# Two cross attentions over 77 context keys: queries and keys packed without padding, scores as fp32r products, row sums out of the value product, division after a transpose

## The edit

A strip of 32 partitions now holds two heads of 16 without padding. The keys are kept twice, once with the odd and once with the even heads of each strip zeroed (`keep`), and the maximum takes a row of the head that is zeroed, where a third copy of the keys (`km`) has ones. Queries and keys are split into a high and a low fp32r part, and each score product becomes three fp32r products. The two middle quarters of `vs` hold ones, so the value product delivers the row sums as well, and the product with `ones` is gone; each pass writes its own half of `psO`. The result is copied, transposed to tokens (`turn_values`), multiplied by the inverse sums there, and transposed back (`turn_back`). The maxima are transposed into a bank of their own, items have two banks in place of three, and all filler matmuls are gone but those ahead of the first query transpose. VectorE issues `shift(n + 1)` ahead of `row_max(n + 2, 0)` as before, and `spread` after both. Column loads of the key norm's weights become broadcasts with a mask and a sum. The diff is cut to its core.

```diff
@@ -116,10 +116,11 @@
     NST = 4
     N = B * NST
     RX = 6
-    NF = 3
+    NF = 2
     CT = 5
     KB = B * CTX
     CHUNK = KB // 2
+    WIDE = CTX + 1
     LASTROWS = KB - (CT - 1) * P
 
     def rows_of(i):
...
-        qs = sb("qs", [P, 2, NST, S])
-        keys = sb("keys", [P, NST, KB])
+        keep = sb("keep", [P, 2])
+        one = sb("one", [P, 2])
+        others = sb("others", [P, 2])
+        qh = sb("qh", [P, 2, 2, S], F32R)
+        ql = sb("ql", [P, 2, 2, S], F32R)
+        shifted = sb("shifted", [P, 2, S], F32R)
+        kh = sb("kh", [P, 2, 2, KB + 2], F32R)
+        kl = sb("kl", [P, 2, 2, KB + 2], F32R)
+        km = sb("km", [P, 2, 2, KB + 2], F32R)
...
-            FRONT = [(("cT", 0), 0), (("cT", 1), 0), (("cT", 2), 0), (("xT",), 0)]
-            for st in range(NST):
-                FRONT += [(("kT", st, 0), 0), (("qT", st), 0)] + [(("v", 0), 0)] * (st == 1)
-        FIRST = {(("kT",), 0): 0, (("q", 0), 1): 1} if rope else {(("qT", 0), 0): 0, (("kT", 1, 0), 0): 1}
+            FRONT = [(("cT", 0), 0), (("cT", 1), 0), (("cT", 2), 0), (("xT",), 0), (("kT", 0, 0), 0), (("qT", 0), 0),
+                     (("kT", 1, 0), 0), (("v", 0), 0), (("qT", 1), 0)]
+            FIRST = {(("qT", 0), 0): 0, (("kT", 1, 0), 0): 1}
...
                 items = {(0, 0): [(("xT",), b + 1)],
-                         (1, 0): ([(("kT", b, 1), 0)] if b < 4 else []) + ([(("v", b // 2 + 1), 0)] if b % 2 else []),
+                         (0, 1): [(("qT", 0), b + 1)],
+                         (1, 0): ([(("kT", b, 1), 0)] if b < 2 else []) + ([(("v", b // 2 + 1), 0)] if b % 2 else []),
+                         (1, 1): [(("qT", 1), b + 1)],
                          (2, 0): [(("out", 0), b - 1)],
-                         (3, 0): [(("out", 1), b - 1)],
-                         (st, 1): [(("qT", st), b + 1)]}.get(at, [])
...
+            def mark_keys(what, b):
+
+                if rope:
+                    pool.wait_ge(k_low, b + 1)
+                else:
+                    wait_taken(pool, what, b)
+                o, at = key_columns(what, b)
+                for par in range(2):
+                    last = pool.tensor_scalar(km[:, o, par, at], kl[:, o, par, at], one[:, par:par + 1], None, ALU.add)
+                last.then_inc(k_marked, 1)
...
-                if at >= NF and ORDER[at - NF][0][0] == "top":
-                    pe.wait_ge(q_shifted, ORDER[at - NF][1] + 1)
-                elif at >= NF:
+                if at >= NF:
...
-                    st, at = what[1], slice(what[2] * CHUNK, (what[2] + 1) * CHUNK)
-                    last = terms(ps[:, 0:CHUNK], [(lambda a, c=c: wqk[:, a, c, 1, st, :, :].rearrange("p j e -> p (j e)"),
+                    o, at = what[1], slice(what[2] * CHUNK, (what[2] + 1) * CHUNK)
+                    last = terms(ps[:, 0:CHUNK], [(lambda a, c=c: wqk[:, a, c, 1, o * P:(o + 1) * P],
                                                    lambda a, c=c: cT[:, a, c, at]) for c in range(KD)])
...
+            def turn_top(n):
+
+                pe.wait_ge(s_max[0], n + 1)
+                pe.wait_ge(s_max[1], n + 1)
+                for t in range(TT):
+                    last = pe.transpose(psT[:, t * P:(t + 1) * P], top[:, n % 2, t, :], ident[:])
+                last.then_inc(top_ready, 1)
+
+            def turn_values(o):
+
+                pe.wait_ge(o_copied, o + 1)
+                for r in range(2):
+                    for t in range(TT):
+                        at = slice(r * S + t * P, r * S + (t + 1) * P)
+                        last = pe.transpose(psO[:, at], oE[:, at], ident[:])
+                last.then_inc(o_turned, 1)
+
+            def turn_back(o):
+
+                pe.wait_ge(o_norm, o + 1)
+                for t in range(TT):
+                    last = pe.transpose(psO[:, S + t * P:S + (t + 1) * P],
+                                        oM[:, 4 * t:4 * t + 4, :, :].rearrange("p j r d -> p (j r d)"), ident[:])
+                last.then_inc(o_back, 1)
+
             def scores_wait(n, pair):
                 b, st = divmod(n, NST)
-                if rope:
-                    for i in range(min(((b + 1) * CTX - 1) // P, CT - 1) + 1):
-                        wait_taken(pe, ("kT",), i)
-                    wait_taken(pe, ("qT", st // 2), b)
-                else:
-                    wait_taken(pe, ("kT", st, b // 4), 0)
-                    wait_taken(pe, ("qT", st), b)
+                if n == 0:
+                    pe.wait_ge(k_blank, 3)
+                wait_keys(pe, b, st)
+                wait_taken(pe, ("qT",) if rope else ("qT", st // 2), b)
                 if n + pair:
                     pe.wait_ge(s_max[1 - pair], n + pair)
 
             def scores_part(n, pair, t):
                 b, st = divmod(n, NST)
-                for j in (2 * pair, 2 * pair + 1):
-                    r = slice(32 * j, 32 * j + 32)
-                    last = pe.matmul(psS[:, j % 2, (TT * pair + t) * CTX:(TT * pair + t + 1) * CTX],
-                                     qs[r, b % 2, st, t * P:(t + 1) * P], keys[r, st, columns(b)], start=True, stop=True)
+                o, par = divmod(st, 2)
+                for k in range(3):
+                    for j in (2 * pair, 2 * pair + 1):
+                        r = slice(32 * j, 32 * j + 32)
+                        last = pe.matmul(psS[:, j % 2, (TT * pair + t) * WIDE:(TT * pair + t + 1) * WIDE],
+                                         (qh, ql, qh)[k][r, b % 2, o, t * P:(t + 1) * P],
+                                         (kh, kh, kl)[k][r, o, par, columns(b)], start=(k == 0), stop=(k == 2))
                 return last
 
             def turned_wait(n, half):
+                b, st = divmod(n, NST)
                 if half == 0:
                     pe.wait_ge(q_shifted, n + 1)
+                    pe.wait_ge(k_marked, keys_needed(b, st))
                 if n or half:
                     pe.wait_ge(p_exp, 2 * n + half)
 
             def turned_part(n, half):
                 b, st = divmod(n, NST)
-                for jj in range(2):
-                    r = slice(64 * half + 32 * jj, 64 * half + 32 * jj + 32)
-                    last = pe.matmul(psK[0:CTX, jj, 0:S], keys[r, st, columns(b)], qs[r, b % 2, st, :], start=True, stop=True)
+                o, par = divmod(st, 2)
+                for k in range(3):
+                    for jj in range(2):
+                        r = slice(64 * half + 32 * jj, 64 * half + 32 * jj + 32)
+                        moving = (qh[r, b % 2, o, :], ql[r, b % 2, o, :], shifted[r, n % 2, :])[k]
+                        last = pe.matmul(psK[0:WIDE, jj, 0:S], (kh, kh, km)[k][r, o, par, columns(b)], moving,
+                                         start=(k == 0), stop=(k == 2))
                 return last
 
             def scores(n, pair):
@@ -622,48 +660,45 @@
                     scores_part(m, pair, 1).then_inc(s_ready[pair], 1)
 
             def values(n):
+
                 b, st = divmod(n, NST)
-                par = st % 2
+                par, o = n % 2, n // 2
                 pe.wait_ge(p_exp, 2 * n + 2)
-                if par == 0 and n >= 2:
-                    pe.wait_ge(o_norm, n // 2)
+                if o:
+                    pe.wait_ge(o_low if par else o_norm, o)
+                if n == 0:
+                    pe.wait_ge(zeroed, 2)
                 wait_taken(pe, ("v", b // 2), 0)
                 for j in range(4):
-                    pe.matmul(psO[32 * j:32 * j + 32, 0:S],
-                              vs[0:CTX, b, 4 * (st // 2) + j, 2 * par:2 * par + 2, :].rearrange("p a e -> p (a e)"),
-                              pT[0:CTX, n % 2, j, :], start=(par == 0), stop=False)
-
-            def row_sums(n):
-                par = n % 2
-                if n == 0:
-                    pe.wait_ge(zeroed, 5)
-                for j in range(4):
-                    last = pe.matmul(psO[32 * j:32 * j + 32, S:2 * S], ones[0:CTX, par, :, :].rearrange("p a e -> p (a e)"),
-                                     pT[0:CTX, n % 2, j, :], start=False, stop=(par == 1))
-                last.then_inc(r_ready, 1)
+                    last = pe.matmul(psO[32 * j:32 * j + 32, par * S:(par + 1) * S],
+                                     vs[0:CTX, b, 4 * (st // 2) + j, 2 * par:2 * par + 2, :].rearrange("p a e -> p (a e)"),
+                                     pT[0:CTX, n % 2, j, :], start=True, stop=True)
+                last.then_inc(v_done, 1)
 
             for what, b in FRONT:
-                item(what, b, 6 if rope and (what, b) == (("qT", 0), 0) else 0)
+                item(what, b, 6 if rope and what == ("qT",) else 0)
                 if (what, b) in FIRST:
                     scores(0, FIRST[what, b])
-            item(("top",), 0)
+            turn_top(0)
             scores(1, 0)
             for n in range(N):
-                st = n % NST
                 turned_beside_scores(n, 0)
                 for what, b in slot(n, 0):
```

(142 more changed lines are left out.)

205 lines of the change are left out of this document (90 added, 115 removed).

## The computation

```python
def _L0_xattn_ref(x, y, q_w, q_b, kv_w, kv_b, qn_w, qn_b, kn_w, kn_b, out_w, out_b):
    EPS = 1e-06
    b, s1, c = x.shape                     # 8, 256, 256
    _, s2, _ = y.shape                     # 77
    H = 16
    hd = c // H                            # 16
    scale = hd ** (-0.5)
    q = (x @ q_w.T + q_b).reshape(b, s1, H, hd).transpose(0, 2, 1, 3)
    kv = (y @ kv_w.T + kv_b).reshape(b, s2, 2, H, hd).transpose(2, 0, 3, 1, 4)
    k, v = (kv[0], kv[1])
    q = _layernorm(q, qn_w, qn_b)          # over the 16 of a head
    k = _layernorm(k, kn_w, kn_b)
    q = _apply_rope(q) * scale
    attn = jnp.einsum('bhqd,bhkd->bhqk', q, k)
    attn = jax.nn.softmax(attn, axis=-1)
    o = jnp.einsum('bhqk,bhkd->bhqd', attn, v)
    o = o.transpose(0, 2, 1, 3).reshape(b, s1, c)
    return o @ out_w.T + out_b

x = _layernorm(x + _L0_xattn_ref(x, ctx_1024, ...), axis=-1)
```

## Where the time went without the edit

| what | value |
|---|---|
| median of 3 runs | 2093.05 us |
| profiled execution | 2091.24 us, its span 2089.5 us |
| PE busy | 1797.5 us (86%), 15668 instructions |
| DVE busy | 1179.3 us (56%) |
| ACT busy | 1003.7 us (48%) |
| POOL busy | 745.4 us (36%) |
| granted TensorE clock, mean | 0.929 of full speed |

### Its profile

The page is one execution under the profiler, slowest core; times in us unless marked ns, Lnnn a source line. Parts: engine busy times, 40 slices in busy tenths (PEclk is TensorE's granted clock), DMA queues, the critical chain, the costliest instruction groups (busy, mean ns, idle before and its releaser), DMA issues. The chain is left out here.

```text
span 2089.5 us, 41893 instructions
## 1 busy us (share of the span) xinstructions
PE 1797.5 (86%) x15668; PEld 1422.0 (68%) x15668; DVE 1179.3 (56%) x3027; ACT 1003.7 (48%) x2376; POOL 745.4 (36%) x680
## 2 busy tenths in 40 slices
PE   6888875999759999769999999599959996999994
PEld 5677764666449888646777776466647775788883
DVE  3656664575455545435555555456548772457774
ACT  5656552444234545345455445244436662356663
POOL 2434343776314242323333333211124452334443
PEclk9999997998669999979999999899869996999997
DMA  2000002000054342430000000201010415723334
GB/s 67 12 12 22 12 12 74 1 22 22 27 211 120 123 131 71 140 119 2 11 12 12 11 12 6 71 2 32 17 54 17 134 37 173 263 83 53 53 52 101
DMA packets 97871, 125.52 MB, mean 60 GB/s; under 512 B 8554, under 2 KB 84794, under 8 KB 97642
## 3 DMA queue, kind: packets, MB, share of 16 engines
q1 hardware_dynamic: 84378, 105.07, 15.3%
q0 software_dynamic: 13296, 17.77, 5.0%
HBM read 85.02 MB, written 39.89 MB: 60 GB/s over the span
## 5 line engine op out<-in xcount | busy, mean ns | idle before, releaser
L1876 POOL TENSOR_TENSOR L1a_probs<-L1a_probs,L1a_rinv 128x1024 f32<-128x1024 f32 x64 | 121.3, 1895 | 269.0 <-DVE L1a_rinv L2191 269.0
L1873 POOL TENSOR_TENSOR L0a_probs<-L0a_probs,L0a_rinv 128x256 f32<-128x256 f32 (+1 forms) x128 | 103.2, 827 | 186.7 <-DVE L0a_rinv L2191 186.7
L2183 DVE CUSTOM_DVE_ANT_0 L1a_sbias<-L1a_psS,L1a_bias 128x256 f32<-128x256 f32 x256 | 93.3, 421 | 108.2 <-PE L1a_psS L1984 108.2
L2136 ACT ACTIVATE L1a_probs<-L1a_sbias,L1a_nmx 128x256 f32<-128x256 f32 x256 | 126.5, 498 | 46.7 <-DVE L1a_nmx L2183 46.7
L2863 POOL DMA_INDIRECT moe_sums<-moe_y,moe_xg x39 | 83.2, 2133 | 134.9 <-DVE moe_y L3162 122.9
L2447 POOL DMA_INDIRECT ec_sums<-ec_yk,ec_token_at x32 | 59.0, 1845 | 190.6 <-ACT ec_yk L2568 185.7
L2136 ACT ACTIVATE L0a_probs<-L0a_sbias,L0a_nmx 128x128 f32<-128x128 f32 (+1 forms) x256 | 112.8, 443 | 28.9 <-DVE L0a_nmx L2183 28.9
L2633 DVE TENSOR_TENSOR ec_h<-ec_sg,ec_psU 128x512 f32<-128x512 f32 x64 | 43.9, 687 | 120.1 <-ACT ec_sg L2555 120.1
L2941 PE MATMUL moe_psY<-moe_wts,moe_hT 128*128 (+1 forms) x440 | 104.0, 379 | 0.8 <-ACT moe_hT L3008 0.8
L2480 PE MATMUL ec_psG<-ec_xs,ec_wt 128*128 128x512 f32 x384 | 99.4, 395 | 2.1 <-issue 2.1
L2183 DVE CUSTOM_DVE_ANT_0 L0a_sbias<-L0a_psS,L0a_later 128x128 f32<-128x128 f32 (+1 forms) x256 | 76.2, 354 | 42.9 <-PE L0a_psS L1981 42.5
(11 more groups left out here) (533 smaller groups left out, 5064.9 us busy)
## 6 DMA issues: line engine op xcount, KB each, us to landing
shelf<-in_L_ffn_w_gate SPq DMA_DIRECT2D x8, 1024.0 KB, 9.3
shelf<-in_L_ffn_w_up SPq DMA_DIRECT2D x8, 1024.0 KB, 13.0
ec_wd<-in_L_ffn_w_down SPq DMA_DIRECT2D x8, 1024.0 KB, 6.2
moe_rows<-blank SPq DMA_DIRECT2D x1, 5070.0 KB, 19.7
moe_xg<-moe_rows SPq DMA_DIRECT2D x39, 130.0 KB, 2.1
moe_wts<-in_L_ffn_e_gate SPq DMA_DIRECT2D x8, 512.0 KB, 10.1
moe_wts<-in_L_ffn_e_up SPq DMA_DIRECT2D x8, 512.0 KB, 9.8
moe_wts<-in_L_ffn_e_down SPq DMA_DIRECT2D x8, 512.0 KB, 10.1
```

The source lines that it names most:

```text
L1873: last = pool.tensor_tensor(v, v, bcast(rinv[:, r, :, t], 2, KEYS[t]), ALU.mult)
L1876: last = pool.tensor_tensor(v, v, bcast(rinv[:, r, :, :].rearrange("p h t -> p (h t)"), 2, S), ALU.mult)
L2136: ins = act.activation(probs[:, r, j, at], sbias[:, g % 2, j, at], ACT.Exp, bias=nmx[:, r, j, t:t + 1], scale=-1.0, accum_out=sums[:, r, j ...
L2183: last = dve.tensor_tensor_reduce(out=sbias[:, g % 2, j, at], in0=psS[:, slot + j, at], in1=added, scale=-1.0, scalar=LARGE, op0=ALU.add, ...
```

## Expected

TensorE was taken to bound both 77-key stages. Net 63 us less work, minus 31 us of returned waits, preparation roughly cancelling, gave 32 us less: 2061 us, range 2033 to 2088, with 82% for faster by over 0.5%.

## Timing with the edit

The kernel now needs 3.4% more time.

The kernel after took 2169.48 us, the median of 10 runs (2151.92 to 2183.78), against 2096.77 us before (10 runs on the same chips): a ratio of 1.0344, 95% interval 1.0308 to 1.038. The forecast was 2061 us. The runs of the kernel after differ from each other by up to 1.5%, and the longer ones have the lower mean clock (0.891 at 2151.92 us, 0.874 at 2183.78 us).

A forecast was written before the change was run, and what follows sets the result against it.

The forecast's parts named there:

- TensorE does: Both 77-key stages: TensorE bounds them, busy 170 of 183 us in the first and 147 of 153 us in the second.
- 63 us of work off TensorE's queue: TensorE's queue in both 77-key stages: net work removed, after adding 34.2 us of value transposes there and back.
- 31 us back for waits: Passes with no projection and no transposes behind: TensorE waits for ScalarE, half a microsecond in each of 64 passes.
- the scores as three fp32r products: Score products, three fp32r in place of one fp32: put at nothing, fewer passes but half as many instructions again.
- the other terms: TensorE rows: row sums 44.4, query projections 15.7, key projections 4.7, fillers 25.9, transposes 6.3 us out; value transposes 34.2 in.
- forty: First stage: forty transpose records go, 6.3 us less TensorE work.
- the removed row sums, projections and fillers: TensorE's work in the 77-key stages: row sums 44.4, query projections 15.7, key projections 4.7, fillers 25.9 us less.
- a lost clock: Both loops, fillers gone and new waits: clock 0.70 instead of 0.91 and 0.98, about 2130 us; 7% for slower.
- a third of 250 us: Both loops at the lower clock: some 250 us of remaining work stretched by a third.
- one to three microseconds ahead of each loop: Projected key preparation ahead of each loop: adds one to three microseconds, roughly cancelling with the dropped column loads.

## Afterwards

### Why the prediction was wrong

**The main cause.** The scores from which the row maxima are taken became three fp32r products, each of which loads 128 query columns to stream 78 key columns. With this form alone put back to one fp32 product, the kernel took 2098.9 us against 2169.5 us for the whole change and 2096.8 us for the kernel before: 71 of the 73 us that the change lost. With only the first of the three fp32r products left it took 2095.0 us. It costs in two ways. In TensorE's queue a block of scores takes 0.77 us of weight loads where it took 0.51, and a pass of the second loop at full clock takes 4.44 us where it takes 4.07 with the maxima in fp32; over 64 passes that is an estimate of 0.37 x 64 = 24 us. The rest, about 47 us, goes with the clock: the granted clock is 0.73 and 0.68 in the first and second loop of the kernel after, where it is 0.80 and 0.87 with the maxima in fp32, and was 0.90 and 0.97 before. These lengths of a pass are means over unequal stretches, so here are the same ten passes of the second loop (the length in us, then busy time of TensorE's matmuls and loads, of VectorE, ScalarE and GpSimd, clock, DMA share, GB/s) in the kernel before, after, with the maxima in fp32 and with one fp32r product: 4.76, 4.44, 4.06 and 3.93 us a pass.

```profile
1431.55:1479.19 47.64, 46.75 (x554) 31.98 (x554) 30.98 (x65) 22.71 (x44) 7.95 (x10) 1.00 0.10 29
1501.04:1545.39 44.35, 41.33 (x572) 31.46 (x574) 27.23 (x79) 22.77 (x44) 3.92 (x4) 0.98 0.10 31
1448.53:1489.14 40.61, 37.31 (x501) 27.29 (x502) 26.88 (x79) 22.72 (x44) 3.90 (x4) 1.00 0.11 34
1445.81:1485.06 39.25, 35.49 (x418) 23.46 (x418) 26.89 (x79) 22.70 (x44) 3.90 (x4) 1.00 0.11 35
```

**What bounds the stages.** The prediction said that TensorE does. That held: it is busy 173.06 of 180.93 us in the second loop and 190.96 of 208.99 us in the first. But "busy" is no measure of work done: at 0.50 TensorE was busy all of 22.43 us for 3 passes, and at 0.98 it did 10 passes in 44.35 us.

**The step that failed.** The prediction took 63 us of work off TensorE's queue and gave 31 us back for waits (half a microsecond in each of 64 passes is 32), about 32 us net or half a microsecond a pass. In this sum the scores as three fp32r products stood at nothing; the counts of the other terms came true, but for 42 transpose records that went where it had forty. In the second loop a pass at full clock went from 4.80 to 4.44 us, in the first from 5.43 (19 passes in 103.18 us) to 4.99 (7 in 34.92 us), so 0.36 and 0.44 us: over 31 passes each, 25 us. With both score products in fp32 the second loop's pass was 4.10 us, 0.70 below the kernel before. So at full clock the removed row sums, projections and fillers brought somewhat more than forecast, and the term that was mis-sized is the scores, priced at nothing on the ground of fewer passes of the array. They cost 0.34 us a pass in the second loop, and with the clock they lost some 71 us. What they should have been priced by is loads: eight of 128 columns and four of 77 in a block before, twelve and six after.

The scores are not the whole of the miss. With both score products in fp32 again the kernel took 2094.5 us, 4 us less than the kernel before on the same chip and still above the forecast range of 2033 to 2088 us. In its profiled execution the second loop was 19.9 us shorter than before (127.83 to 147.75 us), but the first, at a clock of 0.83 for 0.90, was 1.3 us longer (180.78 to 179.46), and the preparations took 6.8 us more. The waits came back, but less than the 31 us reckoned: outside its busy time TensorE had 16.1 us in the two loops before, 25.9 us after, and 35.3 us with the scores in fp32, 10 and 19 us more.

The Trainium skill, TensorE: Matmul & The Clock Gate, section "LDWEIGHTS (loading the stationary operand)", says that "A 32×128 weight load takes the same time as a 128×128 weight load". The trace agrees: between 1370 and 1500 us of the kernel before, a load of 32 x 128 for the scores has a mean of 185 ns and one of 128 x 128 for the query projections 188 ns. A strip of 32 rows saves nothing on the load.

**The clock.** The prediction named a lost clock as the strongest way to a slower kernel, at 2130 us and with 7%, and took the missing fillers and new waits for its cause. (Its own terms, a third of 250 us on top of 2061, make 2144 us.) The danger was real and larger. Against 31 passes at full clock, the loops of the kernel after run 180.93 - 31 x 4.44 = 43 us and 208.99 - 31 x 4.99 = 54 us over, those of before -1 us (147.75 - 31 x 4.80) and 179.46 - 31 x 5.43 = 11, so about 87 us more, which takes in whatever waits the slow stretches hold. Less the 25 us gained in the queue, that is the 62.7 us by which the loops grew. The cause was another than the one named. The kernel before without any filler in its loops took 2096.7 us, as with them, and the kernel after with the fillers put back took 2152.2 us, so fillers give back 17 to 27 of the 73 us and not the rest. And waits do not set the two kernels apart ahead of the fall. Here are 14 us of the kernel after up to a fall of the clock, what follows, and then 14 us of the kernel before at the head of its second loop, where the clock stays full:

```profile
1530.00:1544.00 14.00, 13.13 (x181) 10.06 (x183) 7.48 (x21) 6.93 (x15) 1.05 (x1) 1.00 0.06 20
1544.00:1546.00 2.00, 2.00 (x24) 1.00 (x16) 1.17 (x2) 1.10 (x2) 0.00 (x0) 0.50 0.00 0
1362.00:1376.00 14.00, 12.85 (x161) 9.33 (x160) 6.86 (x13) 6.35 (x12) 0.00 (x0) 1.00 0.01 1
```

TensorE was idle for 0.87 us ahead of the fall, with one wait of 0.73 us in it, and for 1.15 us where no fall came; a wait of 0.90 us right behind that stretch of the kernel before left its clock full as well. Once the clock was at half, TensorE was busy in the records for all of 22.43 us and the clock did not come back in that time.

By the Trainium skill, TensorE: Matmul & The Clock Gate, section "HAM oscillation — how this bites in real kernels", the clock falls when TensorE waits for data between its bursts. The trace does not agree: the clock fell at 1544 us after 14 us in which TensorE was busy for 13.13 us and never waited longer than 0.73 us, and over the 22.43 us at 0.50 the records leave it no wait to fill.

**The preparation.** The forecast had one to three microseconds ahead of each loop, about cancelled. From a stage's first transposes to its first shift of queries it was 5.4 us more in the first (35.6 to 41.0) and 3.5 us in the second (18.1 to 21.6). With the maxima in fp32 it stays at 39.8 and 20.8, part of why that kernel is no faster than the one before: its second loop is 10.0 us shorter and its first 3.6 us longer, at a clock of 0.80 against 0.90.

**What stays open.** Why the clock falls with the three products is not settled. Streaming 128 columns in place of 78 past the same loads left the median at 2160.8 us (4 runs), and one fp32r product, which gives the array the least to do, brought the clock of the second loop from 0.68 back to 0.85. Both speak against a plain lack of work in the array, and for the string of loads; neither shows the mechanism. Nor do the runs say how the loss of clock splits between the loads and the products that follow them, as every run that has fewer loads also has fewer products, or why the first loop stays at a clock of 0.78 to 0.83 in the three kernels whose maxima went back to fewer products, where it has 0.90 in the kernel before, with or without fillers.

### What to carry to other kernels

Price a small matmul by its weight load when the load has more columns than the stream: three fp32r products in place of one fp32 product (two records, two loads) took no more of the queue where each streams 256 columns past a load of 78 (4.07 us a pass against 4.10), and lost where 128 columns are loaded for 78. A quantity that only shifts a softmax, such as the row maximum, needs no split at all: its first product alone gave the shortest pass of all kernels tried, 3.94 us (at 2095.0 us the whole kernel was no faster than the one before). And before a sum in microseconds is trusted, read the granted clock beside it: a change of form in the most frequent block can cost more in clock than it moves in the queue.

### What the runs showed of the hardware that was not expected

- The clock stood at half with TensorE busy in every moment of the records, 22.43 of 22.43 us, and fell there after 14 us with only 0.87 us idle. A full busy share is no sign of a full clock.
- The clock varies from execution to execution: runs of one and the same kernel lie between 2151.92 us at a mean clock of 0.891 and 2183.78 us at 0.874.
- Filler matmuls of full width, 48 records in the first loop and 24 in the second, gave back 17 to 27 of the 73 us. Taken out of the kernel before, they cost nothing that shows (2096.7 us), as the first loop got 7.7 us shorter and the second 4.4 us longer.
- Pairs of 32-row loads into different strips do not overlap in their pace: 0.11 us a pair at full clock and 0.215 at half, 128 columns each. Streaming 128 columns past each in place of 78 added 0.04 us to a pass with 24 such products.
